# Gathers divided anew between three engines, with six gathered tiles and an earlier raw attention

## The edit

The gathered tiles become six (GD). All gathers now read the lower copy of keys and values (KVB[0:D]), so the copies of keys to the upper half go, and of the values only one of two copies stays. In two steps GpSimd makes 16 of 24 gathers (9, then 7), VectorE 4 (2 and 2) and ScalarE 4 (1, then 3). The offsets of two steps lie side by side, and each engine loads its own once in two steps: 16 registers on GpSimd, 4 each on VectorE and ScalarE. VectorE loads behind its maximum instead of ahead of it. The exclusive or on the picked indices goes, since there is no swapped upper half any more. The 8 chunks of raw attention follow the convolved pairs 8, 10 .. 22, where they followed 11, 13 .. 23 and the last one stood behind all pairs; the ReLU goes ahead by two pairs, and the last chunk takes its PSUM banks from the same ring as the others.

```diff
--- before.py
+++ after.py
@@ -42,7 +42,7 @@
 QUADS = NP // 4
 TRIOS = (NP + 2) // 3
 TURN_LAG = 7
-GD = 4
+GD = 6
...
 def conv_item(n):
 
     g, m = n // 24, n % 24 - 8
-    return g * HALF_ITEMS + (I_CQ + 2 * (m + 8) if m < 0 else I_CKV + 2 * m + 2 * max(0, (m - 2) // 2))
+    return g * HALF_ITEMS + (I_CQ + 2 * (m + 8) if m < 0 else I_CKV + 2 * m + 2 * ((m + 1) // 2))
 
 
 def att_item(src, c):
 
 
-    return I_CKV + min(4 * c + 8, 32) + 2 * c if src == 0 else I_LAST + max(2 * c, 4 * c - 4)
+    return I_CKV + 4 * c + 2 + 2 * c if src == 0 else I_LAST + max(2 * c, 4 * c - 4)
 
 
 def ring_of(i):
 
-    return 1 if any(i == g * HALF_ITEMS + att_item(0, c) + k for g in range(2) for c in range(NCH - 1)
+    return 1 if any(i == g * HALF_ITEMS + att_item(0, c) + k for g in range(2) for c in range(NCH)
                     for k in range(2)) else 0
...
-        ARENA = 31110
+        ARENA = 31110 + 2 * 6 * KVW
...
-        def pair_offsets(hl, p):
-
-            return IDXR[:, hl * 8 * NBLK + 16 * p:hl * 8 * NBLK + 16 * p + 16]
+        pool_upper = (((12, 0, 0), (13, 0, 1), (14, 0, 2)), ((15, 0, 0),))
+        dve_upper = (((2, 1, 0), (3, 1, 1)), ((0, 0, 1), (1, 0, 2)))
+        act_upper = (((0, 1, 2),), ((1, 1, 0), (2, 1, 1), (3, 1, 2)))
+
+        def offsets_at(hl, p, at, n):
+
+            start = hl * 8 * NBLK + 32 * (p // 2) + at
+            return IDXR[:, start:start + n]
...
-                        slots = IDXR[:, hl * 8 * NBLK:(hl + 1) * 8 * NBLK].rearrange("o (p s) -> o p s", s=16)
-                        for blk in range(2):
+                        slots = IDXR[:, hl * 8 * NBLK:(hl + 1) * 8 * NBLK].rearrange("o (p s) -> o p s", s=32)
+                        for blk in range(4):
                             for side in range(2):
-                                at, k = 8 * side + 3 * blk, 8 * h + 3 * side
-                                sp.dma_start(slots[:, :, at:at + 3], IDX[blk:blk + 63:2, k:k + 3]
+                                at, k = (12 + 3 * (0, 2, 1, 3)[blk] if side else 3 * blk), 8 * h + 3 * side
+                                sp.dma_start(slots[:, :, at:at + 3], IDX[blk:blk + 61:4, k:k + 3]
...
-            pool_regs = [pool.alloc_register(f"offset{j}") for j in range(6)]
+            pool_regs = [pool.alloc_register(f"offset{j}") for j in range(16)]
...
-                            if m == 9:
+                            if m == 7:
                                 for k in range(3):
 
                                     pool.wait_ge(s_in[k], b * 256 + 16 * ((24 * g + 7 - k) // 3 + 1))
                                 settle(pool)
-                            if m >= 9 and m % 2:
-                                chunk = chunk_of(RAW[0], (m - 9) // 2)
+                            if 7 <= m < 23 and m % 2:
+                                chunk = chunk_of(RAW[0], (m - 7) // 2)
...
-                            def k_to_upper(p):
-                                pool.wait_ge(s_tbe, hd * TP + p + 1)
-                                settle(pool)
-                                for w in range(2):
-                                    last = pool.tensor_copy(twos[D:P, 2 * p:2 * p + 2, 1 - w, 0:D],
-                                                            twos[0:D, 2 * p:2 * p + 2, w, 0:D])
-                                last.then_inc(s_kv2, 1)
-
                             for p in range(TP):
                                 sg = SG[p % 3].rearrange("p (u s d) -> p u s d", u=2, s=4)
                                 feat = sg[:, :, 1:4:2, :]
                                 rc = RC[:, 4 * (p % 3):4 * (p % 3) + 4].rearrange("p (u s) -> p u s", u=2)
                                 pool.wait_ge(s_rc, hd * TP + p + 1)
                                 if p >= 1:
-                                    pool.wait_ge(s_v2, 2 * (hd * TP + p))
-                                if p >= 4:
-                                    pool.wait_ge(s_kv2, hd * TP + p - 3)
+                                    pool.wait_ge(s_v2, hd * TP + p)
                                 settle(pool)
                                 pool.tensor_tensor(feat, feat, rc.unsqueeze(3).broadcast_to([P, 2, 2, D]),
                                                    ALU.mult).then_inc(s_nrm, 1)
                                 pool.wait_ge(s_nrm, hd * TP + p + 1)
                                 settle(pool)
-                                for side in range(2):
-                                    here, there = slice(D * side, D * (side + 1)), slice(D - D * side, P - D * side)
-                                    pool.tensor_copy(twos[there, 2 * p:2 * p + 2, 1, D:2 * D],
-                                                     twos[here, 2 * p:2 * p + 2, 0, D:2 * D]).then_inc(s_v2, 1)
-                                if p >= 3:
-                                    k_to_upper(p - 3)
-                            for p in range(TP - 3, TP):
-                                k_to_upper(p)
-
-                            pool.wait_ge(s_kv2, (hd + 1) * TP)
-                            pool.wait_ge(s_ir[hl], (b * 2 + hp + 1) * 64)
+                                pool.tensor_copy(twos[0:D, 2 * p:2 * p + 2, 1, D:2 * D],
+                                                 twos[D:P, 2 * p:2 * p + 2, 0, D:2 * D]).then_inc(s_v2, 1)
+
+                            pool.wait_ge(s_v2, (hd + 1) * TP)
+                            pool.wait_ge(s_tbe, (hd + 1) * TP)
+                            pool.wait_ge(s_ir[hl], (b * 2 + hp + 1) * 128)
                             settle(pool)
                             for p in range(NP):
-                                pool.load(pool_regs, pair_offsets(hl, p)[:, 0:6])
+                                if p % 2 == 0:
+                                    pool.load(pool_regs, offsets_at(hl, p, 0, 16))
                                 if p >= GD:
                                     pool.wait_ge(s_o, hd * NP + (p - GD + 1))
                                     settle(pool)
                                 for j in range(6):
+                                    off = pool.snap(pool_regs[6 * (p % 2) + j], min_val=0, max_val=LAST)
+                                    pool.tensor_copy(G[p % GD][0:D, j // 3, j % 3, :], KVB[0:D, bass.ds(off, KVW)])
+                                for j, blk, i in pool_upper[p % 2]:
                                     off = pool.snap(pool_regs[j], min_val=0, max_val=LAST)
-                                    last = pool.tensor_copy(G[p % GD][0:D, j // 3, j % 3, :],
-                                                            KVB[0:D, bass.ds(off, KVW)])
+                                    last = pool.tensor_copy(G[p % GD][D:P, blk, i, :], KVB[0:D, bass.ds(off, KVW)])
                                 last.then_inc(s_gp, 1)
...
-                        conv(range(8, 24), lambda m: m >= 11 and m % 2 and attend_raw((m - 11) // 2))
-                        attend_raw(NCH - 1)
+                        conv(range(8, 24), lambda m: m % 2 or attend_raw((m - 8) // 2))
...
-                    if m >= 11 and m % 2:
-                        attend(0, (m - 11) // 2)
+                    if m >= 8 and m % 2 == 0:
+                        attend(0, (m - 8) // 2)
...
-            attend(0, NCH - 1)
...
-            act_regs = [act.alloc_register(f"offset{k}") for k in range(2)]
+            act_regs = [act.alloc_register(f"offset{k}") for k in range(4)]
...
                             def load_offsets(p):
-                                act.load(act_regs, pair_offsets(hl, p)[:, 12:14])
+                                if p % 2 == 0:
+                                    act.load(act_regs, offsets_at(hl, p, 20, 4))
 
                             def gather(p):
                                 if p >= GD:
                                     act.wait_ge(s_o, hd * NP + (p - GD + 1))
-                                for j in range(2):
+                                for j, blk, i in act_upper[p % 2]:
                                     off = act.snap(act_regs[j], min_val=0, max_val=LAST)
-                                    last = copy(G[p % GD][D:P, 1, 1 + j, :], KVB[D:P, bass.ds(off, KVW)])
+                                    last = copy(G[p % GD][D:P, blk, i, :], KVB[0:D, bass.ds(off, KVW)])
                                 last.then_inc(s_ga, 1)
...
-                            act.wait_ge(s_kv2, (hd + 1) * TP)
-                            act.wait_ge(s_ir[hl], (b * 2 + hp + 1) * 64)
+                            act.wait_ge(s_v2, (hd + 1) * TP)
+                            act.wait_ge(s_tbe, (hd + 1) * TP)
+                            act.wait_ge(s_ir[hl], (b * 2 + hp + 1) * 128)
...
-                        order.after(nc.vector.tensor_scalar(upper(IU), upper(IU), 1, None, ALU.bitwise_xor))
...
-                                dve.load(dve_regs, pair_offsets(hl, p)[:, 8:12])
+                                if p % 2 == 0:
+                                    dve.load(dve_regs, offsets_at(hl, p, 16, 4))
 
```

(21 more changed lines are left out.)

## The program it belongs to

```python
# layer 0 (v is _gn(x))
qkv = _conv2d(v, w_qkv)
agg = _conv2d(_conv2d(qkv, w_dw, groups=3 * td, pad=2), w_pw, groups=3 * HEADS)
ms = concatenate([qkv, agg], axis=1)        # 64 groups of q, k, v with 8 channels
q, k, v = relu(q), relu(k), pad(v, 1.0)
kv = einsum('bgnd,bgne->bgde', k, v)
out = einsum('bgnd,bgde->bgne', q, kv)
out = out[..., :-1] / (out[..., -1:] + EPS)
x = x + _conv2d(out, w_proj)
# layer 1, NH = 4 heads, D = 64, blocks of 64 tokens, T = 6
qb, kb = qr.mean(axis=3), kr.mean(axis=3)
_, lut = top_k(einsum('bhnd,bhmd->bhnm', qb, kb), T)
kg, vg = take_along_axis(kr, lut), take_along_axis(vr, lut)   # 6 * 64 keys for each query block
p = softmax(einsum('bhnqd,bhnkd->bhnqk', qr, kg) * scale)
o_s = einsum('bhnqk,bhnkd->bhnqd', p, vg)
# c_q, c_k: softmax of q and k over the 64 channels of a head
kvb, ksum = einsum('bhmkd,bhmke->bhmde', c_kr, vr), c_kr.sum(axis=3)
kv_q, ks_q = comp @ kvb, comp @ ksum        # comp: 1 for the blocks not picked
o_l = (c_qr @ kv_q) / (c_qr . ks_q + EPS) @ proj_lw.T + proj_lb
x = x + einsum('oc,bcl->bol', out_w, o_s + o_l)
```

## The kernel as it stood

| | |
|---|---|
| Median of 3 runs | 8511.65 us (8501.63 to 8530.29) |
| Profiled execution, its time | 8498.16 us |
| Its span in the trace | 8496.3 us |
| Mean granted clock of TensorE | 0.928 of full |
| Busy: PE, DVE, ACT, POOL | 85%, 61%, 43%, 39% |
| Chain that ended last: PE, DVE, ACT, issue, POOL | 58%, 21%, 9%, 7%, 0% |

### Its profile

The page is one execution under the profiler, slowest core; times in us unless marked ns, Lnnn a source line. Parts: engine busy times, 40 slices in busy tenths (PEclk is TensorE's granted clock), DMA queues, the critical chain, the costliest instruction groups (busy, mean ns, idle before and its releaser), DMA issues.

```text
span 8496.3 us, 233835 instructions
## 1 busy us (share of the span) xinstructions
PE 7210.6 (85%) x77292; PEld 4687.4 (55%) x77292; DVE 5219.0 (61%) x12139; ACT 3672.4 (43%) x9783; POOL 3289.8 (39%) x9700
## 2 busy tenths in 40 slices
PE   8978899788997889978899788997889978899788
PEld 4555555555555555555555555556555555555555
DVE  4575655756557565575655756557565575655756
ACT  2245622556225562255522555225552255522555
POOL 1245522455224552245521455224552245522545
PEclk9998999889999899988999989998899988999889
DMA  3201132011320113211132111321113211122101
GB/s 101 67 17 28 41 89 67 19 27 41 88 67 19 27 47 81 67 24 23 51 77 67 24 23 53 74 67 25 22 53 74 67 26 21 58 70 67 28 19 58
DMA packets 304147, 416.41 MB, mean 49 GB/s; under 512 B 162769, under 2 KB 175249, under 8 KB 298577
## 3 DMA queue, kind: packets, MB, share of 16 engines
q1 hardware_dynamic: 302928, 401.11, 19.6%
HBM read 85.46 MB, written 67.63 MB: 18 GB/s over the span
## 4 chain that ended last, share of the span: by engine, by line
PE 58%; DVE 21%; ACT 9%; issue 7%; DMA 4%; DVEq 1%; ACTq 0%; POOL 0%; SPq 0%; POOLq 0%
PE PS L644 11%; PE PS L708 8%; PE PS L935 5%; ACT arena L1110 4%; DVE arena L1166 4%; DVE arena L1256 4%; PE PS L860 4%; PE PS L688 4%; PE PS L800 3%; ACT arena L1004 3%; PE PS L869 3%; PE PS L900 3%; PE PS L847 3%; PE PS L676 2%; DVE arena L1363 2%
## 5 line engine op out<-in xcount | busy, mean ns | idle before, releaser
L1004 ACT ACTIVATE arena<-PS 128x128 f32<-128x128 f32 (+4 forms) x4544 | 1671.5, 391 | 1915.0 <-PE PS L644 608.7
L575 POOL COPY arena<-arena 64x129 f32 x6144 | 1527.2, 292 | 1136.5 <-PE PS L906 1089.7
L1166 DVE COPY arena<-PS 64x256 f32<-64x256 f32 (+5 forms) x1656 | 762.9, 473 | 1060.7 <-PE PS L708 532.2
L1166 DVE COPY arena<-arena 64x129 f32 x4096 | 951.8, 293 | 506.0 <-PE PS L906 445.5
L644 PE MATMUL PS<-arena 64*64 64x256 f32 x18432 | 1040.1, 377 | 43.2 <-issue 29.0
L500 POOL TENSOR_TENSOR arena<-arena 128x384 f32<-128x384 f32 x384 | 331.9, 866 | 1638.5 <-PE PS L644 1630.1
L644 PEld LDWEIGHTS PS<-arena 64*64 64x64 f32 x18432 | 739.1, 132 | 368.0 <-issue 156.6
L1256 DVE RECIPROCAL arena<-arena 128x512 f32<-128x512 f32 x256 | 857.6, 3350 | 135.1 <-ACT arena L1052 135.1
L800 PE MATMUL PS<-W,BUF 128*128 128x192 f32 x4096 | 812.9, 346 | 27.2 <-ACT BUF L1032 20.5
L505 POOL TENSOR_TENSOR BUF<-BUF,arena 128x512 f32<-128x512 f32 x256 | 327.4, 1279 | 1296.9 <-ACT arena L1040 1296.9
L840 PE MATMUL PS<-arena 64*64 64x192 f32 x8192 | 674.2, 372 | 152.8 <-POOL arena L575 120.3
(11 more groups left out here) (102 smaller groups left out, 10417.7 us busy)
## 6 DMA issues: line engine op xcount, KB each, us to landing
arena<-arena SPq DMA_DIRECT2D x384, 289.0 KB, 4.5
arena<-arena SPq DMA_DIRECT2D x384, 256.0 KB, 4.6
BUF<-in_x SPq DMA_DIRECT2D x18, 2048.0 KB, 11.5
kv_rows<-arena SPq DMA_DIRECT2D x256, 130.0 KB, 3.2
arena<-kv_rows SPq DMA_DIRECT2D x256, 130.0 KB
arena<-arena SPq DMA_DIRECT2D x256, 128.0 KB, 2.3
out<-BUF SPq DMA_DIRECT2D x64, 512.0 KB, 2.6
arena<-in_taps SPq DMA_DIRECT2D x96, 112.0 KB, 2.8
```

The lines of the kernel that those rows point to most:

```text
L575: last = pool.tensor_copy(G[p % GD][0:D, j // 3, j % 3, :], KVB[0:D, bass.ds(off, KVW)])
L1004: return nc.scalar.activation(o, i, ACT.Copy)
L1166: return nc.vector.tensor_copy(o, i)
```

## Expected

In the attention steps the path from exponent to exponent through ScalarE, not TensorE, was taken to set the pace. Attention steps 75, token stage 50 and raw attention 25 us made 8,511 minus 150, given as 8,365 us, range 8,240 to 8,530.

## On the chip

New time over old: 0.967, so faster.

| | before | after |
|---|---|---|
| Median | 8515.7 us (8501.6 to 8530.3, 4 runs) | 8233.5 us (8230.9 to 8237.3, 4 runs) |
| Ratio | | 0.967, 95% interval 0.965 to 0.969 |
| Span of the profiled execution | 8496.3 us | 8229.1 us |
| Granted clock | 0.928 | 0.931 |
| Busy: PE, DVE, ACT, POOL (us) | 7211, 5219, 3672, 3290 | 7204, 4681, 3601, 3434 |

The account below looks back on a forecast made before the run.

Parts of the forecast that it names:

- the term of the attention steps: Attention steps of a head: net 0.2 to 0.3 us saved per two steps, 512 times, about 75 us.
- ScalarE's register load: Attention steps: made once in two steps, it takes up to 0.51 us per two steps off the path between exponents.
- room for GpSimd to run ahead: Attention steps: six tiles let GpSimd run ahead while TensorE sums the complements; no separate size given.
- VectorE's halved gathers had slack in most steps: Attention steps: VectorE's gathers, halved by the change, had slack in most steps; no gain was counted for them.
- GpSimd's 16 gathers in two steps: Attention steps: at 6.05 us for 24, they take 4.03 us, under the 4.5 that two steps will need.
- The first two steps of a head: Start of each head: they lengthen by 0.5 us each, behind the transfer that TensorE waits for anyway.
- The strongest way to slower: GpSimd's load of sixteen registers, 2.5 us, is exposed: about 6 us lost in each of 32 heads, 8,620 us; slower 0.14.
- Token stage: VectorE's subtraction, 0.81 us beside GpSimd's copies and 0.48 without, speeds up as three of four copies go: 50 us.
- Raw attention: Sums behind the convolutions: raw divisions end one pair earlier, taking 25 us of the 83.4 us wait for VectorE.

## Afterwards

### Why the prediction fell short

The forecast was a gain of 150 us, to 8,365 (8,511 less 150 is 8,361); the gain was 282 us, and 8,233.5 lies 6.5 us below the range that I gave. The direction was right, and the right stage was named first. The step that failed is the term of the attention steps: 75 us forecast, 253 measured. It counted ScalarE's register load alone and put VectorE's wait for a gathered tile at nothing.

**The main cause is the two further gathered tiles, and the forecast put no price on them.** With six tiles and nothing else the kernel before took 8,304.6 us, 202 us less. The change with four tiles took 8,504.4 us, as much as before. With four tiles VectorE's gather for a later step waits until TensorE has applied an old tile, and the maximum of the next scores stands behind it in VectorE's queue; it began 1.09 us after the scores were done, and 0.18 us with six tiles. The page before had this in one row, VectorE's copies between SBUF tiles with 506.0 us of idle time ahead of them, 445.5 of it ended by TensorE's last product on a tile. I read six tiles only as room for GpSimd to run ahead; but with six tiles alone TensorE's wait for GpSimd ahead of the scores fell only from 120.3 to 103.6 us.

**"VectorE's halved gathers had slack in most steps" held by count and missed the price, and the halved gathers were not the gain either.** I followed two steps of the timeline, and in both the exponent waited for ScalarE. The next exponent, 2.35 us later, had idled 0.53 us for VectorE's maximum. In all, the exponent waited for that maximum in 407 of 1,024 steps, 345.4 us, in the later part of a head in every third step. Over a whole head the steps repeat in threes, about 2.06, 2.06 and 2.70 us, and the long one holds VectorE's division for three pairs. A cycle has to be read over its longest period. But halving VectorE's gathers is not what helped: the changed kernel with four gathers on VectorE again, and short register loads, took 8,086.1 us.

**ScalarE's register load was a true cause, and that 75 us was near what it brings by itself is in part luck.** 512 times 0.2 us is 102; I lowered it to 75 for stretches at a lower clock, which no row priced. With that load alone halved, the kernel before took 8,451.5 us, 55 us less. In the attention steps six tiles alone gave 192 us and the halved load alone 47, yet the kernel that has both, with the rest of the change and the old division, gained 400. The waits ahead of the exponent say why the single gains don't add up to that. Before, it waited 345.4 us for VectorE's maximum and 129.6 us for no engine, which is where the register load stands. With six tiles alone these were 79.0 and 215.8 us, with the halved load alone 396.7 and 1.1, and in the kernel with both 106.0 and 3.3. Each limit taken away left more time to the other. That these two alone make up the 400 was not run.

**GpSimd's 16 gathers in two steps were compared with the wrong pace.** I held 4.03 us against a pace of 4.5. Freed of the tile wait and the load, two steps can take 3.74 us, and in the change they take 4.05 in the mean and some 4.3 once GpSimd's lead is used up. GpSimd copies without a pause there, 0.27 us for each gather, and TensorE waits 289.9 us for it. With 12 gathers on GpSimd the kernel is 147 us faster than the change. That run also loads fewer registers on GpSimd (12 for 16) and more often on VectorE, so the 147 us are of the division with its loads. The first two steps of a head were to lengthen behind a transfer, at no cost; the first scores became 18.6 us longer in all and the complements behind them 7.5 shorter, so some 11 us showed.

**The strongest way to slower did not come.** I took 1.36 us of idle time for the load of six registers. The load itself took 0.78 us, and that of sixteen 1.06, not 2.5.

**Token stage: 50 us forecast, 24 measured, and the neighbour was another.** I read VectorE's subtraction as slow beside GpSimd's copies, three of every four of which go. The slow one of the two that I read began while GpSimd's product ran, and the change keeps that product; the copy came only at the subtraction's end:

```profile
3821.30 0.61 POOL L552 TENSOR_TENSOR arena<-arena,SM 128x256 f32<-128x256 f32 x1 [0.65 <-DVE SM L1344]
3821.39 0.81 DVE L1363 TENSOR_TENSOR arena<-arena,SM 128x256 f32<-128x256 f32 x1
3822.09 0.64 POOL L558 COPY arena<-arena 64x128 f32<-64x128 f32 x2 [0.17 <-POOL arena L552]
```

Of the 512 subtractions before, the 264 that shared 0.5 us or more with the product took 0.80 us in the mean, and the 43 that shared less than 0.1 us with it took 0.43. After the change 321 of 512 still took over 0.5 us, where 333 did before; the mean of all went from 671 to 602 ns, 35 us in all. What made the stage 24 us shorter was not isolated by a run. The Trainium skill (SBUF — State Buffer, section "SBUF: two separate sides") says that when VectorE's operation has two inputs in SBUF and GpSimd's reads SBUF, whichever starts first holds a shared pair of ports for its whole instruction, and the other is blocked. The trace agrees in direction: this subtraction has two such inputs, and the longer the product still ran beside it, the longer it took.

**Raw attention: 25 us forecast, nothing measured.** The wait for VectorE in the sums fell from 83.4 to 18.7 us, but TensorE's wait for the store of the last convolved pair, whose copy stands behind the last division on VectorE, grew from 10.9 to 87.2 us. The convolution became 71.1 us longer, the sums 71.2 shorter: a wait moved.

### What to carry to other kernels

When an in-order engine waits for a buffer to come free, look at what stands behind that wait in its queue. The price of too few buffers is the delay of that later work, and one more buffer can be worth more than moving work away. Before work goes to an idle engine, compare its time with the pace that the other parts of the change will allow, not with the pace of before. Change two limits that lie close behind each other together, and read a periodic loop over its longest period.

### What was not expected of the hardware

The time of a register load does not follow the number of registers. In slots counted from the start of a row of 32 or 16, ScalarE took 491 ns for two registers at slot 12, 308 for four at slot 12, 16 or 20, and 1124 for five at slot 19. VectorE took 342 for four and 1065 for ten at slot 12; GpSimd 778 for six, 811 for twelve and 1057 for sixteen, all at slot 0. It looks as if four that begin at a multiple of four go together and others one by one. Counted so, every load above took 225 to 342 ns for each group or single register, as in 1124 ns for five singles and 1057 for four groups; that is argued from these numbers and not shown by itself. The Trainium skill (DMA: Bandwidth & Descriptors, section "Latency and other measured facts") puts the floor of a tensor_load at about 600 ns; the loads of four registers here took 308 and 342, and the measurement decides.
